# Routed attention with stationary values, probabilities divided on POOL before their transposes, and folded norms

### What does this kernel compute?

```python
def _rmsnorm(x, gamma):
    normed = x / jnp.maximum(jnp.linalg.norm(x, axis=-1, keepdims=True), 1e-12)
    return normed * x.shape[-1] ** 0.5 * gamma
...
    xq = _rmsnorm(xq, gamma)
    ctx = _rmsnorm(ctx, gamma)
    q = (xq @ q_w).reshape(b, -1, h, dh).transpose(0, 2, 1, 3)
    kv = jnp.einsum('hdi,bni->bhnd', kv_w, ctx)
    k, v = (kv[..., :dh], kv[..., dh:])
    v = v * scores_kv[:, None, :, None]
    q = _apply_rope(rope_q[:, None], q)
    k = _apply_rope(rope_k[:, None], k)
    ...
    k = jnp.concatenate([nk, k], axis=2)
    v = jnp.concatenate([nv, v], axis=2)
    sim = jnp.einsum('bhid,bhjd->bhij', q, k) * dh ** (-0.5)
    attn = jax.nn.softmax(sim, axis=-1)
    out = jnp.einsum('bhij,bhjd->bhid', attn, v)
    out = out.transpose(0, 2, 1, 3).reshape(b, -1, h * dh)
    return out @ out_w
...
h = h + _L0_attn_ref(_layernorm(h, axis=-1), ...)   # light_out + routed rows, others a null token
h = h + _L0_ffn_ref(_layernorm(h, axis=-1), ...)
```

### What was edited?

Sequences 1 to 3 are gathered by POOL in the light block, where sequence 0 was gathered; ScalarE sums the squares of the rows there. Rows are no longer scaled: the inverse norm goes into the rope factors and into the gain of the values. The exponential sums its own row; VectorE takes the reciprocal, POOL multiplies the probabilities by it, and they are transposed two steps after their scores instead of one; ScalarE instead of VectorE copies them back. In the last product the values are stationary and the probabilities move, so that the output comes out transposed, for four units into one bank that VectorE copies once; the transposes of the output go. The null key's probabilities of a tile are transposed by themselves and multiplied with null values times the output weights, worked out once. Projections of the output, this product, and the state matmuls of the feed-forward become side tasks in a common order with two banks, and the merge of sequences 0 and 1 is spread over the last steps.

```diff
+            def squares(act, b):
+                act.wait_ge(got_rows[b], 16 * 2 * (KSEL // P))
+                if b >= 2:
+                    act.wait_ge(squared, b - 1)
+                for t in range(2 * (KSEL // P)):
+                    i = nc.scalar.activation(junk[:, b % 2 * EB + t, :], h_rows[b][:, t, :], ACT.Square, accum_out=h_ss[:, b, t:t + 1])
+                i.then_inc(squared, 1)
...
+                if g >= NT - (B - 1):
+                    return routed(g - (NT - (B - 1)))
...
-                    gather_routed(pool, 0, h_rows0, h_rope0)
+                    for b in range(B):
+                        gather_routed(pool, b, h_rows[b], h_rope[b])
...
+                    squares(act, B - 1)
+                    act.wait_ge(squared, B)
+                    nc.scalar.activation(h_ss[:], h_ss[:], ACT.Sqrt, scale=1.0 / D).then_inc(h_rooted, 1)
...
+            FRONT = ["x0", "x1", "q0", "q1", "k0", "k1", "v0", "tq0", "v1", "tq1", "tk0", "tk1"]
+            AHEAD = [["x0", "x1"], ["q0", "q1"], ["k0"], ["k1"], ["v0", "tq0"], ["v1", "tq1"], ["tk0"], ["tk1"]]
...
+            def side_names(step):
+                b, i = divmod(step, UB)
+                names = [(n, b + 1) for n in AHEAD[i]] if b + 1 < B else []
+                if step == 2:
+                    names.append(("null", 0))
+                if step == 26:
+                    names.append(("state", 0))
+                if step >= 7 and (step - 7) % HC == 0:
+                    names.append(("out", (step - 7) // HC))
+                return names
...
+                elif name == "null":
+                    for c in range(HC):
+                        i = nc.tensor.matmul(bank[0:H, 0:D], h_nv[:, H * c:H * c + H], wo[:, c, :], start=(c == 0), stop=(c == HC - 1))
+                elif name == "state":
+                    pe.wait_ge(f_loaded, 48)
+                    for q in range(3):
+                        for mm in range(DC):
+                            for c in range(DC):
+                                i = nc.tensor.matmul(bank[:, q * DC + mm:q * DC + mm + 1], f_w[:, 4 + q, c, mm * P:(mm + 1) * P],
+                                                     f_bias[:, 3, c:c + 1], start=(c == 0), stop=(c == DC - 1))
+                else:
+                    after(pe, nth["null", 0])
+                    pe.wait_ge(oT_ev, b + 1)
+                    pe.wait_ge(pn_ev, b + 1)
+                    for c in range(HC):
+                        nc.tensor.matmul(bank[:, 0:D], oT[:, c, :], wo[:, c, :], start=(c == 0), stop=False)
+                    i = nc.tensor.matmul(bank[:, 0:D], pnT[:], nvw[:], start=False, stop=True)
+                i.then_inc(side_done[m % 2], 1)
...
+                if name[0] == "v":
+                    produced(act, m)
+                    act.wait_ge(scaled, 1)
+                    i = nc.scalar.activation(val[:, b % 2, j, :, :].rearrange("p h d -> p (h d)"), bank, ACT.Copy,
+                                             scale=vgain[:, b, j:j + 1])
...
-                    nc.gpsimd.memset(val[:], 1.0).then_inc(val_set, 1)
-                    for b in range(1, B):
-                        gather_routed(pool, b, rows[b], rope[b])
...
+                    for u in range(UNITS):
+                        pool.wait_ge(rden_done, u + 1)
+                        at = 2 * (u % HC)
+                        nc.gpsimd.tensor_tensor(probs(u), probs(u),
+                                                rden[:, (u // HC) % 2, at:at + 2].rearrange("p (h o) -> p h o", o=1)
+                                                .broadcast_to([P, 2, SEEN]), ALU.mult).then_inc(norm_done, 1)
+                        b, t = divmod(u - UB - 6, UB)
+                        if 0 <= b < EARLY and t < GT:
+                            gather_early(b, t, t + 1)
...
+                    for step in range(LAST):
+                        if 2 <= step <= UNITS + 1:
+                            u = step - 2
+                            act.wait_ge(pT_done, u + 1)
+                            nc.scalar.copy(probT[:, u % 2].rearrange("p j e q -> p (j e q)"), ps_p[:]).then_inc(pT_ev, 1)
+                        if step < UNITS:
+                            act.wait_ge(max_done, step + 1)
+                            for e in range(2):
+                                h = 2 * (step % HC) + e
+                                i = nc.scalar.activation(prob[:, (step // HC) % 2, h, :], ps_s[:, step % 2, e, 0:SEEN], ACT.Exp,
+                                                         bias=nmx[:, step % 2, e:e + 1], scale=SCALE,
+                                                         accum_out=den[:, (step // HC) % 2, h:h + 1])
+                            i.then_inc(exp_done, 1)
+                        if step >= 6 and (step - 6) % HC == 0:
+                            g = (step - 6) // HC
+                            act.wait_ge(pn_done, g + 1)
+                            nc.scalar.copy(pnT[:], ps_s[0:H, step % 2, 0, 512 - P:512]).then_inc(pn_ev, 1)
+                        for n, b, m in sides[step]:
+                            act_side(act, n, b, m)
...
+                    pe.wait_ge(null_set, 2)
+                    for step in range(LAST):
+                        if step >= 6 and (step - 6) % HC == 0:
+                            g = (step - 6) // HC
+                            pe.wait_ge(norm_done, (g + 1) * HC)
+                            pe.wait_ge(exp_done, min(step - 1, UNITS))
+                            if g:
+                                pe.wait_ge(pn_ev, g)
+                            nc.tensor.transpose(ps_s[0:H, step % 2, 0, 512 - P:512], prob[:, g % 2, :, KSEL], ident[:]
+                                                ).then_inc(pn_done, 1)
                         if step < UNITS:
                             b, s, c = unit(step)
                             if step % UB == 0:
-                                for k in range(2):
-                                    pe.wait_ge(front_ev[k], (b + 1) * EACH)
+                                for n in ("tq0", "tq1", "tk0", "tk1"):
+                                    after(pe, nth[n, b])
+                            if step >= 2:
+                                pe.wait_ge(exp_done, step - 1)
+                            if step >= 8 and (step - 8) % HC == 0:
+                                pe.wait_ge(pn_ev, (step - 8) // HC + 1)
                             for e in range(2):
-                                i = nc.tensor.matmul(ps_s[:, step % 2, e, 0:KSEL + 1],
-                                                     qT[64 * e:64 * e + 64, b % 2, c, s * P:(s + 1) * P],
+                                i = nc.tensor.matmul(ps_s[:, step % 2, e, 0:SEEN], qT[64 * e:64 * e + 64, b % 2, c, s * P:(s + 1) * P],
                                                      kT[64 * e:64 * e + 64, b % 2, c, :], start=True, stop=True)
                             i.then_inc(sim_done, 1)
-                        if 1 <= step <= UNITS:
-                            u = step - 1
-                            pe.wait_ge(exp_done, u + 1)
+                        if 2 <= step <= UNITS + 1:
+                            u = step - 2
+                            pe.wait_ge(norm_done, u + 1)
                             if u:
                                 pe.wait_ge(pT_ev, u)
-                            if step >= 7 and (step - 7) % HC == 0:
-                                pe.wait_ge(oT_ev, (step - 7) // HC + 1)
                             for e in range(2):
                                 for j in range(S):
                                     i = nc.tensor.transpose(ps_p[:, (j * 2 + e) * P:(j * 2 + e + 1) * P],
-                                                            prob[:, u % 4, e, j * P:(j + 1) * P], ident[:])
+                                                            probs(u)[:, e, j * P:(j + 1) * P], ident[:])
                             i.then_inc(pT_done, 1)
-                        for b, n in front_tasks(step) if step < UNITS else []:
-                            pe_front(pe, b, n)
-                        if 2 <= step <= UNITS + 1:
-                            u = step - 2
+                        for n, b, m in sides[step][:1]:
+                            if n != "out":
+                                pe_side(pe, n, b, m)
+                        if 3 <= step <= UNITS + 2:
+                            u = step - 3
                             b, s, c = unit(u)
+                            g = u // HC
+                            if c == 0:
+                                if g:
+                                    pe.wait_ge(oT_ev, g)
+                                if s == 0:
+                                    for n in ("v0", "v1"):
+                                        after(pe, nth[n, b])
                             pe.wait_ge(pT_ev, u + 1)
-                            if u:
-                                pe.wait_ge(pv_ev, u)
```

(117 more changed lines are left out.)

271 lines of the change are left out of this document (145 added, 126 removed).

### Where does the old version spend its time?

How to read it: one execution, slowest core, us unless ns; L and a number is a source line. 1 busy time by engine, 2 the same in 40 slices (tenths; PEclk the granted TensorE clock), 3 DMA queues, 4 the chain that set the end, 5 groups by cost and what they waited for, 6 DMA issues and landing times. The chain is left out here.

```text
span 1538.3 us, 37891 instructions
## 1 busy us (share of the span) xinstructions
PE 1415.8 (92%) x15238; PEld 1058.6 (69%) x15238; DVE 929.0 (60%) x3525; ACT 711.1 (46%) x1955; POOL 245.0 (16%) x274
## 2 busy tenths in 40 slices
PE   5889999999999999999998985988879989999996
PEld 4667888888888888888887862655734634645544
DVE  5889888665655565655656446767754445445422
ACT  3757778677777774555443541222211221312312
POOL 6785000000000000000000206000041060330202
PEclk9999999999999999999999997999979989999999
DMA  6433122200000000000000103000031040130101
GB/s 194 135 103 123 63 73 89 98 13 9 13 13 12 13 12 9 12 13 12 13 12 6 26 2 117 4 21 18 12 58 29 0 109 0 59 50 0 55 0 55
DMA packets 55749, 63.66 MB, mean 41 GB/s; under 512 B 13984, under 2 KB 49184, under 8 KB 55456
## 3 DMA queue, kind: packets, MB, share of 16 engines
q1 hardware_dynamic: 48160, 41.94, 8.6%
q0 software_dynamic: 7424, 19.41, 5.8%
HBM read 35.10 MB, written 26.23 MB: 40 GB/s over the span
## 5 line engine op out<-in xcount | busy, mean ns | idle before, releaser
L260 PE MATMUL ps_a<-xT,wqkv 128*128 128x128 f32 x2048 | 271.1, 284 | 21.7 <-DVE mx L472 13.4
L433 ACT ACTIVATE prob<-prob,nmx 128x192 f32<-128x192 f32 x512 | 226.5, 444 | 112.0 <-DVE nmx L476 111.8
L260 PEld LDWEIGHTS ps_a<-xT,wqkv 128*128 128x128 f32 x2048 | 246.8, 195 | 33.8 <-issue 20.7
L472 DVE CUSTOM_DVE_ANT_0 prob<-ps_sim,masks 128x192 f32<-128x192 f32 x512 | 151.8, 352 | 112.9 <-issue 112.4
L1666 PE MATMUL fps_g<-fxT,fw 128*128 128x512 f32 x384 | 172.9, 607 | 14.0 <-DVE fz L1808 9.1
L1733 ACT ACTIVATE fgates<-fps_g,fbias 128x512 f32<-128x512 f32 x96 | 62.3, 686 | 245.3 <-PE fps_g L1677 125.4
L1666 PEld LDWEIGHTS fps_g<-fxT,fw 128*128 128x128 f32 x384 | 74.2, 195 | 107.3 <-issue 102.4
L331 PE MATMUL ps_cd<-wo,oT 128*128 128x256 f32 x512 | 129.8, 397 | 10.0 <-issue 9.2
L1677 PE MATMUL fps_g<-fcT,fw 128*128 128x512 f32 x288 | 125.6, 592 | 0.0
L271 PE MATMUL ps_b<-wqkv,xT 128*64 128x256 f32 x1024 | 124.6, 385 | 0.0
L331 PEld LDWEIGHTS ps_cd<-wo,oT 128*128 128x128 f32 x512 | 93.4, 192 | 44.7 <-issue 33.3
(11 more groups left out here) (232 smaller groups left out, 2417.4 us busy)
## 6 DMA issues: line engine op xcount, KB each, us to landing
norm_rows<-h_wqo SPq DMA_DIRECT2D x16, 512.0 KB, 3.1
light_rows<-h_rows SPq DMA_DIRECT2D x16, 512.0 KB, 3.2
out<-fy SPq DMA_DIRECT2D x32, 256.0 KB, 2.1
stage<-light_rows SPq DMA_DIRECT2D x61, 128.0 KB, 2.1
fw<-in_ffn_w SPq DMA_DIRECT2D x1, 2048.0 KB, 9.0
wqkv<-in_wqkv SPq DMA_DIRECT2D x3, 512.0 KB, 4.6
h_wkv<-in_table,idc POOLq DMA_INDIRECT x64, 3.5
h_wkv<-in_heavy_kv_w SPq DMA_DIRECT2D x1, 1024.0 KB, 5.0
```

What stands on the lines that cost most here:

```text
L260: i = nc.tensor.matmul(ps[:, m * P:(m + 1) * P], wqkv[:, c, col + m * P:col + (m + 1) * P], xT[:, c, :], start=(c == 0), stop=(c == DC - 1))
L433: i = nc.scalar.activation(prob[:, u, :, h, :], prob[:, u, :, h, :], ACT.Exp, bias=nmx[:, u, h:h + 1], scale=SCALE, accum_out=den[:, at:at ...
L472: i = nc.vector.tensor_tensor_reduce(prob[:, u, :, h, :], seen(e, l), mask, 1.0, -3.4e38, ALU.add, ALU.max, mx[:, u, h:h + 1])
```

### What were the times without the change?

| | |
|---|---|
| median time | 1531.96 us |
| profiled execution, time | 1540.08 us |
| profiled execution, span | 1538.3 us |
| PE / PEld busy | 92% / 69% |
| DVE / ACT / POOL busy | 60% / 46% / 16% |
| 960 to 1120 us: PE busy | 137.4 of 160 us |
| 960 to 1120 us: granted TensorE clock by 40 us stretches | 0.93, 0.91, 0.91, 0.86 |

### What was predicted before the run?

The prediction took in-order TensorE, idle mostly while waiting for VectorE, to bound the routed stage. Savings of 4.5 + 7.9 + 16 + 8 + 8 = 44.4 us took 1531.96 to about 1488 us, range 1472 to 1505.

### Faster or slower?

New time over old: 0.9605, so faster.

The changed kernel takes 1472.59 us (1472.07 to 1476.07, 4 runs) against 1532.97 us before (1529.36 to 1540.41, 4 runs): the ratio is 0.9605, 95% interval 0.9566 to 0.9644, or 60.4 us less. The two profiled executions lie 64 us apart.

| | before | after | difference |
|---|---|---|---|
| up to the end of light attention | 923.3 | 915.5 | -7.8 |
| routed stage | 208.8 | 160.8 | -48.0 |
| feed-forward | 406.2 | 398.0 | -8.1 |

A forecast was written before the change was run, and what follows sets the result against it.

The forecast's parts named there:

- Values stationary, 16 us saved: Routed stage, values times probabilities: 1.00 us a unit, estimated 0.5 us saved with values stationary, 16 us over 32 units.
- The transposes and the waits for the division, 8 us: Routed stage: output transposes and waits for its division go, about 1 us a group of four units, 8 us in all.
- The start, 4.5 us: Start of the routed stage: TensorE's 5.19 us wait for the null keys, of which about 4.5 us would go.
- the wait for normalised rows, 7.9 us: Routed stage, after the first unit: TensorE's 7.90 us wait for normalised rows would go, about 7.9 us saved.
- The tail, 8 us: Last 25.1 us before the feed-forward: merging and state matmuls there move earlier, put at 8 us saved.
- POOL should mostly hide: Routed stage: POOL's new 514-element multiplication, near 1.28 us, under the shortest unit and two steps ahead, should mostly hide.
- the slower kernel that the prediction thought possible: Routed stage: longer chain one unit at a time, some 6 us each, 192 instead of 150 us, kernel near 1550; slower: 0.03.

### Why was the prediction right, and where its sum was not?

The kernel was forecast 44 us faster, at 1488 us within 1472 to 1505; it measured 1472.59 us, 0.6 us inside the range. The direction and the place were right, and the forecast of 44.4 us for the routed stage (from the end of light attention to the first gate matmul of the feed-forward) stands beside 48.0 measured, from 208.8 to 160.8 us. That the sum came so close is luck: two large terms were mis-sized in opposite senses. And a gain outside the stage was not in the sum.

- **The main cause.** TensorE works in order, and before the change it stood in the routed stage waiting for VectorE, and worked at a lower clock. In the first 24 of 32 units (a unit is 128 queries of a sequence in two heads) it idled 23.7 us of 132.7 and its granted clock was 0.90; after the change it idles 1.2 of 97.9 us at 1.00. This is shown by taking it apart in the old kernel: with VectorE's null value and division replaced by one copy the stage went from 208.8 to 192.3 us, and with the norms of the later rows left out besides to 180.0 us, with the clock of the 24 units at 0.93 and 0.98. These two give 28.8 of the 48.0 us without touching the order of TensorE's own instructions.
- **"Values stationary, 16 us saved" was the term that was too large.** It took half a microsecond a unit, from the price of an instruction with 64 weight columns elsewhere, and multiplied by 32. The product does span 0.66 instead of 1.00 us, but with the operands put back in the changed kernel the stage grew by 4.2 us only, from 160.8 to 164.9, and only 2.9 us of that, in the 24 units, is clear of the 2.2 us by which two traces of the same stage differ (its 24 units took 97.92 us in both). A span is no price where instructions overlap. The change also adds work to TensorE that the sum left out: the null values' product, 1.89 us once, and 0.27 + 0.69 us a tile.
- **"The transposes and the waits for the division, 8 us" was too small by half.** The single copy alone took 16.5 us off. The sum read the waits only from the steady part of the last sequence, where they are 1.2 us or less, while in the first three two of the waits in every other tile are 2.3 and 2.4 us; and it gave no price to the clock. The same 48 projection matmuls took 24.5 us before and 22.6 after, the same 40 output matmuls 12.7 and 10.0.
- **The clock behind the waits.** After a 2.31 us wait at 1006.6 us four transposes span 1.08 us instead of 0.66, at a granted clock of 0.50, the lower of the two levels; the output matmuls that follow a 2.40 us wait span 3.36 us at 0.57, and 1.97 us at 1.00 after a wait of 1.18. The Trainium skill, "TensorE: Matmul & The Clock Gate", Part 1, says that activity releases the throttle and that the engine has two clocks, 1.2 and 2.4 GHz. The traces agree in sense.
- **The start, 4.5 us, and the wait for normalised rows, 7.9 us, were in the right place and somewhat too small.** The start fell from 24.8 to 18.4 us, 6.4. Leaving the later norms out took 12.3 us off: the 7.7 us wait and lower clock behind it.
- **The tail, 8 us, was too large.** The last stretch fell by 9.4 us, but the seven units before it became 2.5 us longer, net 6.9; in a second trace of the same stage the net was 4.7. The 24 one-column matmuls for the feed-forward, 3.25 us, moved into those seven units, and the clock fell behind them though TensorE did not wait there: the next 4.3 us ran at a granted clock of 0.50, with scores that span 1.23 instead of 0.70 us.
- **"POOL should mostly hide" was right.** Its product takes 1.05 us, and TensorE waits for it 3.4 us in all, only after the last sequence has no side work to offer. So the slower kernel that the prediction thought possible, with the longer chain of a unit run one unit at a time, did not come about. (Its price does not follow from its numbers: 192 - 150 = 42 us on top of 1532 make 1574 us and not some 1550, unless part of the savings is kept.)
- **The feed-forward's 8.1 us were not in the sum.** Before, POOL's first product of the feed-forward started 7.1 us after its input was ready, TensorE waited 6.81 us behind it instead of 1.27, and the next 24 gate matmuls took 13.28 instead of 10.56 us. It was POOL's first product since its reduction over the partitions in light attention, and started 6.9 us behind a pair of instructions that change POOL's configuration. Now POOL's first product, and that pair, lie in the routed stage, where POOL waits 21.5 us for its input anyhow, and the stall is gone. The one-element product that the change puts at the head of the feed-forward is not what does it: without it the feed-forward takes 399.0 us, with it 398.0, and put alone into the old kernel it left 406.4 of 406.2 us.
- What is left, 60.4 - 48.0 - 8.1 = 4.3 us, falls before the stage, in a part that ended anywhere from 911.8 to 925.3 us with either code; it is not put down to the change. The changed kernel without the one-element product, with the same stage, took 1483.99 us in the median, and no trace shows where the runs longer than the traced one lost it; so where in the range the kernel came out is luck too.

Moving the copy of the probabilities back to VectorE left the 24 units at 98.3 against 97.9 us, though VectorE was 68.7 instead of 56.9 us busy. So the gain does not come from a lighter VectorE as such. What went is results that TensorE wanted at once: four small operations in a chain before the output could be transposed, a copy before the next transposes could use the bank, rows scaled in the middle of the stage. What remains open is the rest of the stage's gain, 48.0 - 28.8 = 19.2 us. Against the old kernel with the copy and without the later norms the changed one is 8.4 us shorter at the start, 10.4 in the 24 units (2.9 of them by the stationary values) and 4.7 in the last stretch, and 4.3 longer in the seven units; the earlier start, the freed banks and the earlier merge were tried in no run alone.

### What carries over to other kernels?

Where an in-order engine is the bound, count its waits over a whole period of the stage, not over its calmest part, and add what its clock loses behind each wait; here that was worth more than cheaper matmuls (28.8 against 4.2 us). Put the division where its result is wanted two steps later, and give work between steps a bank of its own; the changed kernel does both, and no run here shows what either is worth alone. Price a faster instruction by how much nearer one unit's start comes to the next (here 0.00 to 0.26 us), not by its span (0.34). Where an engine has to change its configuration, let the change fall where it waits for something else (here 8.1 us).

### What was not expected of the hardware?

POOL's first product after its reduction over the partitions started 6.9 us behind the pair of MODIFY_POOL_CONFIG that stands before it, in the kernel before with its input ready, and moving it forward moved the stall. The same holds in all eight traces: where that first product lies in the feed-forward it starts 6.9 to 7.6 us behind the pair, and where it lies in the routed stage the pair comes early enough. The pair returns before two later groups of POOL's products in the old feed-forward, and there the product follows it in 0.1 us (1328.4 to 1328.5 us). The Trainium skill, "GPSIMD Engine Reference", 2.1 Instruction dispatch, gives about 6 us for the first call of freshly loaded code, with no instruction to be seen in the profile; the size is near, and the traces agree in that nothing is shown between the pair and the product. That it is the reduction which makes the change necessary is read from the order of instructions; no run left the reduction out.

The product on a 64-column tile gave 0.14 us for each product, though its span fell by 0.34 us. The Trainium skill, "TensorEngine Tiling (Array Packing)", Key Properties, says that a change of tiling mode drains the engine; the scores before and after this product use other tiles, so a part may be lost there, which no run here shows by itself. What the traces show is that the product starts 1.81 us after the four projection matmuls before it, and 1.72 us with the probabilities stationary, and that the gain is least where a transpose or a projection follows it.

In the changed kernel TensorE did not wait from 1035 to 1045 us, and the clock fell all the same: behind 24 one-column matmuls, 3.25 us of them, the granted clock was 0.50 for the next 4.3 us, and 0.60 for 4.2 us in the second trace of the same stage. No run moved these matmuls back alone.

Up to 925 us the length of the same instructions varied by 13 us between traces. In the four that ended latest (923.3 to 925.3 us) the second group of 16 projection matmuls, at 20 us, took 3.69 to 3.79 us; in three of the four others it took 2.05 us, in the fourth 3.45. Whether one thing causes the other was not tried.
